# VectorE takes a slot's row maximum before its remainders and the projection's sum

**Trace summary.** The page is one execution under the profiler, slowest core; times in us unless marked ns, Lnnn a source line. Parts: engine busy times, 40 slices in busy tenths (PEclk is TensorE's granted clock), DMA queues, the critical chain, the costliest instruction groups (busy, mean ns, idle before and its releaser), DMA issues.

```text
span 2092.7 us, 49451 instructions
## 1 busy us (share of the span) xinstructions
PE 1996.1 (95%) x16562; PEld 1415.8 (68%) x16562; DVE 1525.3 (73%) x5339; ACT 1384.2 (66%) x2762; POOL 1414.5 (68%) x2701
## 2 busy tenths in 40 slices
PE   4789999999999999999999999999999999999996
PEld 3447776667777767767777767677777676777765
DVE  4777777787777777777787777777777778777641
ACT  1457776667677667777666767666777766677762
POOL 3347776676777667777667777667677766777663
PEclk8899999999999999999999999999999999999997
DMA  6332333332333333333333333333323333323310
GB/s 142 75 92 84 96 101 111 91 93 83 92 101 114 104 93 88 87 86 114 106 96 94 89 86 101 111 91 94 94 83 99 113 107 91 94 82 98 92 43 29
DMA packets 190162, 195.77 MB, mean 94 GB/s; under 512 B 44058, under 2 KB 165018, under 8 KB 189850
## 3 DMA queue, kind: packets, MB, share of 16 engines
q1 hardware_dynamic: 182180, 173.45, 29.5%
q0 software_dynamic: 6144, 16.79, 2.7%
q10 hardware_dynamic: 1584, 2.36, 0.6%
HBM read 37.85 MB, written 17.83 MB: 27 GB/s over the span
## 4 chain that ended last, share of the span: by engine, by line
PE 63%; POOL 13%; SPq 8%; issue 6%; DMA 5%; DVE 3%; ACT 1%; POOLq 0%; ACTq 0%; DVEq 0%
PE pv_bank L945 12%; PE st_bank L905 10%; PE acc_bank L1033 9%; PE s_bank L927 9%; PE ffn_bank L1013 7%; SPq L317 7%; PE front_bank L962 5%; PE front_bank L972 4%; POOL h_lo L465 4%; POOL prob L452 3%; POOL parts L458 3%; POOL res L472 2%; DMA q_aug<-m_parts 2%; PE front_bank L953 2%; PE acc_bank L986 1%
## 5 line engine op out<-in xcount | busy, mean ns | idle before, releaser
L673 DVE CUSTOM_DVE_ANT_0 s_bank<-s_bank,mask 128x512 f32<-128x512 f32 (+3 forms) x2048 | 960.8, 511 | 232.4 <-PE s_bank L927 228.3
L567 ACT ACTIVATE prob<-st_bank 128x512 f32<-128x512 f32 x1280 | 734.4, 598 | 231.1 <-PE st_bank L905 224.5
L452 POOL TENSOR_SCALAR_AFFINE_SELECT prob<-prob 128x256 f32<-128x256 f32 (+1 forms) x1280 | 458.3, 368 | 349.0 <-ACT prob L567 342.0
L905 PE MATMUL st_bank<-q_aug,k_aug 112*128 112x128 bf16 (+3 forms) x3584 | 509.0, 247 | 18.6 <-DMA q_aug<-m_parts 18.2
L927 PE MATMUL s_bank<-k_aug,q_aug 102*128 102x512 bf16 (+3 forms) x2048 | 494.1, 302 | 16.4 <-DVE row_max L673 9.2
L905 PEld LDWEIGHTS st_bank<-q_aug,k_aug 112*128 112x128 bf16 (+1 forms) x3584 | 233.1, 98 | 219.4 <-ACT prob L567 99.6
L465 POOL TENSOR_TENSOR h_lo<-h_full,h_hi 128x512 fp32r<-128x512 f32 x256 | 328.1, 1282 | 78.0 <-ACT h_hi L653 77.9
L945 PE MATMUL pv_bank<-prob,v_aug 128*32 128x512 f32 (+3 forms) x4096 | 357.7, 444 | 5.1 <-POOL prob L452 5.1
L1013 PE MATMUL ffn_bank<-x2T_hi,w1T 128*128 128x256 f32 x1024 | 291.6, 317 | 2.4 <-ACT h_full L649 2.0
L673 DVE DVE_READ_ACCUMULATOR2_ANT row_max<- 128x1 f32 x2048 | 284.0, 139 | 0.7
L649 ACT ACTIVATE h_full<-ffn_bank,b_col 128x256 f32<-128x256 f32 x512 | 215.4, 474 | 94.0 <-PE ffn_bank L1013 78.8
(11 more groups left out here) (145 smaller groups left out, 2853.0 us busy)
## 6 DMA issues: line engine op xcount, KB each, us to landing
q_aug<-parts SPq DMA_DIRECT2D x384, 128.0 KB, 2.4
k_aug<-parts SPq DMA_DIRECT2D x384, 128.0 KB, 2.8
res<-emb SPq DMA_DIRECT2D x32, 512.0 KB, 5.0
yT<-y_raw SPq DMA_DIRECT2D x128, 128.0 KB
inv_denom<-inv_scratch SPq DMA_DIRECT2D x64, 256.0 KB
out<-res SPq DMA_DIRECT2D x32, 512.0 KB, 2.9
emb<-table,ids POOLq DMA_INDIRECT x128, 2.9
q_aug<-m_parts SPq DMA_DIRECT2D x128, 12.0 KB
```

The costliest lines, as they stand in the source:

```text
L452: pool.affine_select(out=v, in_=v, compare_op=ALU.is_ge, fill=0.0, base=0, pattern=pat, channel_multiplier=-1).then_inc(zero_done, 1)
L567: act.activation(prob[:, m, :], st_bank[n % 2][:], ACT.Exp).then_inc(exp_done, 1)
L673: ins = dve.tensor_tensor_reduce(bank_cols, bank_cols, mask[:, T - w:T], 1.0, MASKED, ALU.add, ALU.max, row_max[:, g % 2, GH * h + qb:GH * ...
L905: ins = pe.matmul(st_bank[n % 2][:, col + a - q0:col + z - q0], k_aug[0:rows, par, GH * g + h, q0:q0 + P], q_aug[0:rows, par, GH * g + h, ...
```

**Timings so far.**

- median of three runs: 2094.06 us
- profiled execution, its own time: 2094.42 us
- span of the profiled execution: 2092.7 us
- PE busy: 1996.1 us (95%)
- DVE busy: 1525.3 us (73%)
- ACT busy: 1384.2 us (66%)
- POOL busy: 1414.5 us (68%)
- chain that ended last: PE 63%, POOL 13%, SPq 8%, issue 6%, DMA 5%, DVE 3%
- L673, row maximum, idle before: 232.4 us, of which 228.3 for PE s_bank L927
- L711, q/k remainder, idle before: 124.6 us, of which 124.5 for ACT parts L549

**Computes.**

```python
h = take(weight, x)                                  # [32, 512, 256]
q, k, v = split(layernorm(h) @ W_attn.T)             # 16 heads of 16
s = q @ k.T / sqrt(16) + slope * (pos_k - pos_q)     # causal
h = h + (softmax(s) @ v) @ W_proj.T
Wq = clip(round(W / (mean(abs(W)) + 1e-5)), -1, 1)   # for W1 and W2
h = h + relu(layernorm(h) @ Wq1.T + b1) @ Wq2.T + b2
```

**Modification.** VectorE's own program order within a slot changes, and nothing else. The slot's row maximum (and, in the first iteration, the ternary weights behind it) moves from behind to ahead of the x remainder, the q/k remainder and the projection's sum. No instruction is added or taken away, and every wait stays with its instruction.

```diff
             def iteration(t, par):
                 for slot in range(SLOTS):
+                    max_unit(*score_unit(t, slot))
+                    if t == 0 and slot in TERNARY_SLOT:
+                        ternary(TERNARY_SLOT[slot])
                     b = t + 1
                     if slot - 1 in XT_SLOT and present(b):
                         x_low(b, XT_SLOT[slot - 1], front_bank)
                     if slot - 1 in QK_SLOT and present(b):
                         qk_remainder(b, QK_SLOT[slot - 1], front_bank)
                     b = t - 1
                     if slot - 1 in PROJ_SLOT and present(b):
                         ...
                         r = res[:, 1 - par, 2 * n:2 * n + 2, :]
                         dve.tensor_tensor(r, proj_bank[n][:].rearrange("p (j c) -> p j c", c=C), r,
                                           ALU.add).then_inc(res_add, 1)
-                    max_unit(*score_unit(t, slot))
-                    if t == 0 and slot in TERNARY_SLOT:
-                        ternary(TERNARY_SLOT[slot])
```

**Estimate beforehand.** TensorE was taken to bound the kernel; 0.2 + 0.2 + 0.35 - 0.15 = 0.6 us for each of some 31 batches, 19 us, about 16 after absorption, gave 2110 us, slower by 0.8%, range 2088 to 2132 us.

**After the run.** The kernel now needs 2.0% more time.

The changed kernel takes 2135.94 us, the median of four runs (2135.33 to 2140.13), against 2093.68 us before, also of four (2091.97 to 2098.28); the ratio is 1.0203, 95% interval 1.0182 to 1.0223. It is slower by 42.3 us, clear of the noise, and about 2%. The forecast direction was right, but the time lies above the range.

A forecast was written before the change was run, and what follows sets the result against it.

The forecast's parts named there:

- TensorE bounds the kernel and VectorE's spare time does not matter: Long middle stretch: TensorE busy 1794.10 of 1820 us; VectorE, 1383.18 us busy, has room, but its hand-offs have little slack.
- The q/k remainder would hold TensorE about 0.2 us at the next use of the bank: Next q/k product reusing the bank: remainder, behind the row maximum, ends near 1013.2, holding TensorE about 0.2 us per batch.
- The x remainder would cost another 0.2 us, by analogy: Before the first v product: the x remainder sits as tightly as the q/k one, costing another 0.2 us per batch.
- An earlier maximum would give back 0.15 us: Score banks: an earlier row maximum frees one sooner, a gain of about 0.15 us per batch.
- The projection's sum would cost 0.35 us: Ahead of a packed stretch: VectorE idles about 0.35 us longer per batch, delaying later maxima on which score products wait.
- The total: Whole kernel: 0.6 us for each of some 31 batches, 19 us, about 16 us after absorption by existing waits.
- The way to the other side: Maxima come 0.7 us or more earlier, displaced remainders have slack, half of 26 us idle goes: 2081 us; faster 0.15.

**Why the prediction was right in direction and wrong in size.**

The main cause: VectorE now takes a row maximum of some 0.7 us ahead of remainders that TensorE is waiting for. The remainder frees the one PSUM bank that the x transposes and the q/k and v products share, so TensorE, which has almost no idle time, is held several times in each of some 31 iterations. With the x remainders alone behind the maximum the kernel took 2120.01 us against 2095.05; with the q/k remainders alone 2111.62; with the projection's sum alone 2100.44. In the changed kernel the second x transposition stood 0.50 us for the first x remainder; given another bank, with VectorE's order untouched, it did not, and the time fell from 2135.94 to 2119.56 us.

An iteration has 40 slots, and the figures below are TensorE's mean time from the start of one to the start of the next, over 27 or 28 iterations of the middle stretch.

- **TensorE bounds the kernel and VectorE's spare time does not matter.** Right. VectorE's idle time ahead of the maxima rose by 222 us, its busy time by only 8.1 us, and what TensorE was held in each iteration set the result.
- **The q/k remainder would hold TensorE about 0.2 us at the next use of the bank.** Right as far as it went: slot 11, with the next q/k product, grew by 0.24 us. (The times it read, a remainder ending at 1013.2 against a product at 1013.10, give 0.1 us.) Left out were the same bank in slot 24, where the maximum parts are transposed (+0.17 us, against -0.17 us in slot 30, where a wait for GpSimd vanished), the projection in slot 13 (+0.14 us, by way of ScalarE and GpSimd), and, with these remainders alone, 0.18 us more waiting for the maximum parts. The q/k part alone costs 0.52 us an iteration in place of 0.2.
- **The x remainder would cost another 0.2 us, by analogy.** This is the step that failed. The prediction priced only the first v product, in slot 4, which grew by 0.36 us. It passed over the second x transposition, in slot 2, which reuses the bank straight after the first remainder: +0.50 us. Together these holds are 0.86 us, over four times the term. The trace of before held the warning: the first remainder ran from 999.93 to about 1000.6, and the second transposition started at 1000.68, so there was no room for 0.7 us between them.
- **An earlier maximum would give back 0.15 us.** Right: the score product of slot 3 no longer waits for a maximum, and the slot is 0.15 us shorter. With this gain the x part comes to 0.70 us.
- **The projection's sum would cost 0.35 us.** It measured 0.20 us. The mechanism was right: VectorE idled 0.95 us in place of 0.51 ahead of its packed stretch, and the score product of slot 18 was held 0.65 us longer by a maximum. But the prediction let the existing wait for the maximum parts absorb only "a little", and it absorbed 0.39 us of it, as the hold stands between the making and the use of those parts.
- **The total.** The forecast was 0.6 us an iteration, 19 us, less a little; it measured 1.28 us, 40 us. The x and q/k terms were short by 0.66 and 0.32 us, the sum's was 0.15 too large, and the parts overlap by 0.14 us.
- **Not in the forecast: the first iteration.** There the ternary weights moved ahead of the first x remainder as well, and the second transposition stood 2.77 us. With the x remainders alone behind the maximum that iteration was 2.3 us longer.
- **The way to the other side**, that the maxima come sooner and the remainders have slack, failed on the slack. Its gain exists (slot 3) but is 0.15 us an iteration.

Two points of the Trainium skill bear on this. PSUM — Partial Sum Buffer, section Engine vs sequencer instructions, says that VectorE's queue is strictly first in, first out. The trace agrees: ScalarE's copy ended near 1024.45, and the remainder still started only at 1024.98, behind the second piece of the maximum, which had itself started at 1024.60. Perfetto Trace Analysis, section Identifying the Most-Contended Engine, warns that the busy share of matmuls is no good measure of how close a kernel is to its roofline, because they are pipelined. This case gives a reason of its own for that caution: over 28 iterations that took 35.4 us longer, the busy time of the same matmuls rose by 12.4 us at the same granted clock, so a part of the loss was booked as work.

**What to carry to other kernels.**

On a helper engine that works in order, put the operation that frees a buffer or feeds the bottleneck engine soonest ahead of one whose result is due a slot or two later, even if the helper then idles for its input. To price a reorder, list every consumer of each delayed operation, with the data and the buffer reuse apart, and read each one's own slack; one site does not stand for its neighbours. And check what lies between a new hold and the next existing wait: a hold ahead of a transfer that is already waited for can be largely free, as 0.39 of 0.65 us were here.

**What had not been expected.**

The largest new wait of TensorE, 19.1 us for the row maximum, stood for the cheapest part of the change: it was there, at 19.7 us, in the kernel that moved the projection's sum alone and lost only 5.4 us. The kernel that moved the q/k remainders alone lost 16.6 us, and they appear in its list of waits with one wait of 0.4 us, beside 3.5 us more waiting for the maximum parts. They showed in the weight loads, with 8.8 us of idle time for the remainder ahead of the q/k products and 14.3 us ahead of the transposition of the maximum parts (0.8 us and none before), and in the slot times. Also, the effects of single hand-offs were local: each part alone changed the same slots as in the changed kernel, within 0.02 us, except slot 19, in which the wait for a DMA takes up what came before.
